# Attention scores of a transformer block: the low part of the keys kept on both halves of the partitions, and the second score product taken over all 128 rows

## The chip, the cores and the metric

One Trainium2 chip, eight cores. Every core runs the same program on its own batch element (512 tokens of 512 features); nothing passes between the cores. The metric is the device time in microseconds of the slowest core. Each core has five instruction streams: PE (matrix products and transposes), DVE, ACT and POOL (elementwise work), and SP, which here only issues DMA transfers. Every stream runs in program order, and a stream waits for another only on a semaphore that the program names.

## What is computed

One block with layer norms that are shifted and scaled by a condition, attention with 8 heads of 64, and a gated feed-forward network of 1408 hidden units. Cut to what matters here:

```
h = layernorm(x) * (1 + ca) + sa
q, k, v = h @ Wq + bq, h @ Wk + bk, h @ Wv + bv          # each 512 x 512, 8 heads of 64
scores  = q @ k.T / sqrt(8)                              # per head, 512 x 512
weights = softmax(scores)
x = x + ga * (concat(weights @ v) @ Wo + bo)
h = layernorm(x) * (1 + cb) + sb
x = x + gb * ((silu(h @ Wgate) * (h @ Wup)) @ Wdown)
```

## The kernel before, in words

All products run in a 32-bit format with reduced precision (fp32r). To keep precision the kernel splits an operand into a high part (what fp32r keeps) and a low part (the rest), and adds the products that matter. Heads are taken in four pairs of two; the queries of a pair are one tile of 128 rows (64 rows for each head) by 512 tokens, and the keys likewise.

**From projection to scores.** The projection of pair p (12 products of 512 columns, L499) ends in a bank. ACT writes the high part, q_hi or k_hi (`proj_hi`, L879), DVE the low part, q_lo or k_lo (`proj_lo`, L1165). For each head w of the pair the score product wants, over 128 rows, the head's own q_hi in its own 64 rows and the same head's q_lo in the other 64 (tile qt), against k_hi in both halves (tile kt). Engines write rows to rows, so for pairs 1 to 3 these tiles are put together by DMA transfers from SBUF to SBUF that SP issues: `spread_q` four of 128 KB (L409, L411), `spread_k` four (L419). Pair 0 has no transfers; ACT and DVE write its parts straight into place.

**The score product.** `scores(h, sts)` fills up to four banks of 128 query rows by 512 keys. The first product (L534) runs over 128 rows and gives (q_hi + q_lo) k_hi; the second (L536) runs over the head's own 64 rows and adds q_hi k_lo. The first products of all blocks of the call come first, then the second ones. For heads 2 to 7 a call with three blocks and a call with one block stand apart, with transposes of the weights between them.

**The order around it.** PE's program is written out by hand: the projections of pairs 0 and 1 and of the queries of pair 2, the values and the scores of heads 0 and 1 come before a loop over heads. In step h of the loop PE transposes the weights of head h (`turn`, L549), multiplies the weights by the values (`pv`, L558 and L559), takes one of the last three projections in steps 0, 1 and 2 (`fill`: keys of pair 2, queries of pair 3, keys of pair 3; the last is cut into two halves) and the scores of head h + 2. Step 0 begins with a wait for the low parts of all values (v_done). ACT takes the exponentials (L897), the high parts of the transposed weights (L903), and reads each tile of feed-forward weights once for its largest value (`look`, L942): two of these stand in step 1, after the last weights of head 1 and ahead of the high part of the queries of pair 3. DVE takes row maxima (L1176), reciprocals, and low parts of weights (L1185) and of values (L1200). POOL divides the weights by their sums (L1505).

**DVE's order before the loop** is: row maxima of head 0, low part of value block 1, the modulation product GB, `proj_lo(1, 1)` (keys of pair 1), `proj_lo(2, 0)` (queries of pair 2), low parts of value blocks 2 and 3, row maxima of head 1.

**SP's order** is: the early loads, `spread_q(1)`, `spread_k(1)`, `spread_q(2)` (which waits for the scores of head 1 as well, because it overwrites the tile of pair 0), the weights Wo, feed-forward tile 0, a bias, tiles 1 and 2, `spread_k(2)`, `spread_q(3)`, `spread_k(3)`, and then feed-forward tiles 3 to 10.

Of the kernel before, what the change touches and what calls it, by code (L numbers as in the profile page):

```python
# [15 lines left out]
F32 = mybir.dt.float32  # L16
BF16 = mybir.dt.bfloat16
R32 = mybir.dt.float32r
I32 = mybir.dt.int32
# [90 lines left out]
def adaln_block(nc, x, cols, b_v, b_o, wmod, w_q, w_k, w_v, w_o, w_ffn, out):  # L110
    with ExitStack() as ctx:
# [26 lines left out]

        ident = sb("ident", [P, P])
        ones = sb("ones", [P, P])  # L140
        neg_half = sb("neg_half", [P, ST])
        small = sb("small", [P, COLS])
        bv_h = sb("bv_h", [D, H])
        c_th = sb("c_th", [P, KT])
        c_silu = sb("c_silu", [P, KT])
        bq_scaled = sb("bq_scaled", [P, PAIRS])
        sg_half = sb("sg_half", [P, MT])
        sgu_half = sb("sgu_half", [P, MT])
# [4 lines left out]
        stats = sb("stats", [P, ST, 6])  # L153
        mv = sb("mv", [P, ST, 2])
        veps = sb("veps", [P, ST])
        rstd = sb("rstd", [P, ST])
        newt = sb("newt", [P, ST])
        shift = sb("shift", [P, ST])
        negmax = sb("negmax", [P, 2, ST])
        ssum = sb("ssum", [P, 2, ST])  # L160
        squares = sb("squares", [P, MT])
        group_max = sb("group_max", [P, 2])
        all_max = sb("all_max", [1, 2])
        big_flag = sb("big_flag", [1, 2], I32)
        rinv = sb("rinv", [P, 2, ST])
        xr = sb("xr", [P, ST, F])
        gate_a = sb("gate_a", [P, F])
        gate_diag = sb("gate_diag", [P, F])


        xn = sb("xn", [P, ST, F])
# [38 lines left out]


        ffn_tile = nbytes([P, 3, F])
        gate_b = over("gate_b", [P, F], F32, place_of["q_lo"])
# [162 lines left out]


        FILL = {0: (2, 1), 1: (3, 0), 2: (3, 1)}
        SPREAD = 4 * 16

        @block.sync
        def _(sp):
# [19 lines left out]
            def spread_q(pair):  # L402

                sp.wait_ge(pj_done, use_of(pair, 0) + 1)
                if pair > 1:

                    sp.wait_ge(s_ready, ST * 2 * (pair - 1))
                for w, own, other in ((0, slice(0, D), slice(D, P)), (1, slice(D, P), slice(0, D))):
                    sp.dma_start(qt[own, pair % 2, w, :].bitcast(F32), q_hi[own, :].bitcast(F32))\  # L409
                        .then_inc(spread[pair][0], 16)  # L410
                    sp.dma_start(qt[other, pair % 2, w, :].bitcast(F32), q_lo[own, :].bitcast(F32))\  # L411
# [75 lines left out]
        def _(pe):  # L487
# [30 lines left out]
            def scores(h, sts):  # L518
                pair, w = h // 2, h % 2
                pb = pair % 2  # L520
                if sts[0] == 0 and w == 0:

                    pe.wait_ge(pj_done, 2 * pair + 2)
                    if pair == 0:
                        pe.wait_ge(k_copied, 1)
                    else:
                        pe.wait_ge(spread[pair][0], SPREAD)
                        pe.wait_ge(spread[pair][1], SPREAD)
# [327 lines left out]
        def _(act):  # L856
# [14 lines left out]
            def proj_hi(pair, qk):  # L871
                act.wait_ge(pj_ready, use_of(pair, qk) + 1)
                bank = pj_bank(pair, qk)
                bias = bq_scaled[:, pair:pair + 1] if qk == 0 else small[:, BK0 + pair:BK0 + pair + 1]
                if pair:
                    if pair > 1:

                        act.wait_ge(spread[pair - 1][qk], SPREAD)
# [50 lines left out]
            def look(m):  # L929

                act.wait_ge(ffn_loaded[m], 16)
                if m == 0:

                    act.wait_ge(mod_prod[SB], 1)
                elif m == LOOKS_BEFORE_WO:

                    act.wait_ge(spread[PAIRS - 1][0], SPREAD)
                    act.wait_ge(spread[PAIRS - 1][1], SPREAD)
                else:

                    act.wait_ge(looked, m)
# [132 lines left out]
        def _(dve):  # L1074
# [81 lines left out]
            def proj_lo(pair, qk):  # L1156
# [1 line left out]
                bank = pj_bank(pair, qk)  # L1158
                bias = bq_scaled[:, pair:pair + 1] if qk == 0 else small[:, BK0 + pair:BK0 + pair + 1]
                if pair:  # L1160
                    if qk == 0 and pair > 1:

                        dve.wait_ge(spread[pair - 1][0], SPREAD)
                    dst, hi = ((q_lo[:, :], q_hi) if qk == 0 else (k_lo[:, pair % 2, :], k_hi))
                    dve.scalar_tensor_tensor(dst, bank, bias, hi[:, :].bitcast(F32), ALU.add, ALU.subtract)\  # L1165
                        .then_inc(pj_done, 1)
                else:
                    for w, own, other in ((0, slice(0, D), slice(D, P)), (1, slice(D, P), slice(0, D))):
                        hi = (qt, kt)[qk][own, 0, w, :].bitcast(F32)
                        dst = qt[other, 0, w, :] if qk == 0 else k_lo[own, 0, :]  # L1170
# [82 lines left out]
            def diagonal(g):  # L1253
                dve.wait_ge(gate_step, 11 if g else 5)
                if g:

                    dve.wait_ge(gate_mm, 1)
# [379 lines left out]
```

## Time and profile before

| what | value |
|---|---|
| time before | 222.5 us, median of 3 runs (222.2 to 222.9) |
| profiled execution, its own time | 221.31 us |
| its span, slowest core (core 3) | 219.5 us (216.1 to 219.5 over the cores) |
| PE busy | 193.6 us, 88% of the span |
| DVE busy | 148.5 us, 68% |
| ACT busy | 111.4 us, 51% |
| POOL busy | 90.5 us, 41% |
| first score products (L534) | 32 |
| second score products (L536) | 32 |
| attention loop over heads | about 55 us to 124 us of the span |

Times in the rows are microseconds from the start of the span of core 3. A row of a timeline is the start, the length and the engine, with line, operation, output, input and count, and in square brackets the idle time ahead of it and what ended that. "SPq" is the issue of a transfer by SP, not the transfer. In the chain of waits each row is a piece of the chain that ended last: start, length, what. A row of a window is the stretch, its length, then busy time and count on PE, PEld (PE's weight loads), DVE, ACT and POOL, then the granted clock, the DMA engines' busy share and GB/s. The granted clock (PEclk) is a share of full speed: 1.00 is 2.4 GHz and 0.50 is 1.2 GHz.

### The profile page before, as it was taken

To read this page: it belongs to the slowest core of one execution; us is meant where nothing else is said; L and a number is where in the kernel's file an instruction comes from. 1 tells how busy PE (TensorE), PEld (TensorE's weight loads), DVE (VectorE), ACT (ScalarE), POOL (GpSimd) and SP (SyncE) were. 2 spreads that over 40 slices of the span, in tenths; PEclk is the share of its full clock that TensorE was granted. 3 is DMA by queue.
4 is the path that set the end of the run, shared out by engine and by line. 5 is a ranking of instruction groups with operands and counts; after the bars stand their busy time and mean duration, and the time that the engine had idled before them with its cause. 6 is when DMAs were issued, how large, how long until landed. Compare 5 with 4: busy or idle time off the path is not lost.

```text
span 219.5 us, 2771 instructions; the slowest of 8 cores (216.1 to 219.5 us)
## 1 busy us (share of the span) xinstructions
PE 193.6 (88%) x994; PEld 157.8 (72%) x994; DVE 148.5 (68%) x256; ACT 111.4 (51%) x215; POOL 90.5 (41%) x82
## 2 busy tenths in 40 slices
PE   6959699999999999999993997992993899999990
PEld 6859587787876767867772775982992688889970
DVE  0785997976889387999789468699452033333475
ACT  2002978652668799999963538550641022223220
POOL 1184606690338578889977012149420000000022
PEclk9967999999999999999997599999599599999998
DMA  4999999314599543799900000000000000000004
GB/s 85 311 288 330 300 309 277 86 33 96 101 287 306 169 97 90 176 305 318 352 6 0 3 0 6 3 0 3 0 0 9 3 0 0 0 0 3 0 0 191
DMA packets 10419, 24.92 MB, mean 114 GB/s; under 512 B 1184, under 2 KB 1184, under 8 KB 10400
## 3 DMA queue, kind: packets, MB, share of 16 engines
q1 hardware_dynamic: 10400, 24.67, 38.0%
q8 instruction: 12, 0.20, 0.4%
q14 instruction: 7, 0.06, 0.1%
HBM read 20.47 MB, written 1.05 MB: 98 GB/s over the span
## 4 chain that ended last, share of the span: by engine, by line
PE 60%; DVE 16%; DMA 9%; issue 5%; ACT 4%; SPq 3%; POOL 1%; DVEq 0%; ACTq 0%
PE banks L797 18%; PE banks L499 8%; DMA w_raw<-w_ffn 6%; PE banks L575 5%; PE banks L549 4%; PE banks L816 4%; PE banks L822 4%; PE banks L536 3%; DMA wmod_stage<-wmod 3%; PE banks L594 3%; PE banks L534 2%; PE banks L509 2%; PE banks L558 2%; PE banks L559 2%; PE banks L644 2%
## 5 line engine op out<-in xcount | busy, mean ns | idle before, releaser
L1505 POOL TENSOR_TENSOR pr<-pr,rinv 128x512 f32<-128x512 f32 x30 | 32.0, 1092 | 20.6 <-DVE rinv L1181 20.3
L797 PE MATMUL banks<-h_hi,w_ff 128*128 128x256 f32 (+1 forms) x136 | 29.0, 338 | 4.9 <-issue 3.8
L797 PE MATMUL banks<-h_lo,w_ff 128*128 128x256 f32 (+1 forms) x136 | 29.2, 342 | 2.0 <-DVE h_lo L1397 2.0
L797 PEld LDWEIGHTS banks<-h_hi,w_ff 128*128 128x128 f32 x136 | 23.1, 208 | 8.2 <-issue 5.9
L797 PEld LDWEIGHTS banks<-h_lo,w_ff 128*128 128x128 f32 x136 | 23.4, 214 | 4.2 <-DVE h_lo L1397 2.2
L1440 DVE SCALAR_TENSOR_TENSOR a_sb<-tanh_sb,banks 128x256 f32<-128x256 f32 (+1 forms) x17 | 8.5, 499 | 26.6 <-ACT tanh_sb L1056 26.0
L897 ACT ACTIVATE pr<-banks,negmax 128x512 f32<-128x512 f32 x32 | 22.0, 694 | 4.2 <-DVE negmax L1176 4.0
L1595 POOL TENSOR_TENSOR xr<-xr,t 128x512 f32<-128x512 f32 x2 | 2.6, 1335 | 51.3 <-DVE t L1431 51.3
L1185 DVE TENSOR_TENSOR pt_lo<-banks,pt_hi 128x512 fp32r<-128x512 f32 x32 | 20.9, 682 | 3.7 <-ACT pt_hi L903 3.7
L1056 ACT ACTIVATE tanh_sb<-banks,sg_half 128x256 f32<-128x256 f32 (+1 forms) x17 | 9.1, 536 | 25.9 <-PE banks L797 25.9
L903 ACT ACTIVATE pt_hi<-banks 128x512 fp32r<-128x512 f32 x32 | 18.8, 605 | 5.0 <-PE banks L549 4.9
L1069 ACT ACTIVATE g_hi<-g 128x256 fp32r<-128x256 f32 (+1 forms) x17 | 8.2, 481 | 24.4 <-DVE g L1443 24.4
L1176 DVE TENSOR_REDUCE negmax<-banks 128x2 f32<-128x1024 f32 x16 | 19.2, 1209 | 0.8 <-PE banks L536 0.8
L549 PEld LDWEIGHTS banks<-ident,pr 128*128 128x128 f32 x128 | 14.3, 140 | 5.7 <-DVE pt_lo L1185 2.5
L1536 POOL TENSOR_SCALAR w_ff<-w_raw 128x1536 fp32r<-128x1536 int32 x11 | 16.6, 1526 | 3.7 <-ACT square_out L942 3.7
L549 PE MATMUL banks<-ident,pr 128*128 128x128 f32 x128 | 17.6, 277 | 0.0
L558 PE MATMUL banks<-pt_hi,v_sb 128*128 128x512 f32 x32 | 14.3, 446 | 3.7 <-DVE pt_lo L1185 3.7
L942 ACT ACTIVATE square_out<-w_raw 128x1536 bf16<-128x1536 int32 x11 | 16.3, 1480 | 1.7 <-DMA w_raw<-w_ffn 1.6
L617 PE MATMUL banks<-ident 128*128 128x128 f32 x96 | 14.0, 311 | 1.7 <-POOL ident L1494 1.7
L1453 DVE TENSOR_TENSOR g_lo<-g,g_hi 128x256 fp32r<-128x256 f32 (+1 forms) x17 | 9.8, 576 | 7.8 <-ACT g_hi L1069 7.8
L822 PE MATMUL banks<-w_ff,g_lo 128*128 128x512 f32 x44 | 12.9, 393 | 2.2 <-DVE g_lo L1453 2.2
L617 PEld LDWEIGHTS banks<-ident 128*128 128x128 f32 x96 | 13.3, 165 | 1.8 <-POOL ident L1494 1.7
(144 smaller groups left out, 402.8 us busy)
## 6 DMA issues: line engine op xcount, KB each, us to landing
w_raw<-w_ffn SPq DMA_DIRECT2D x11, 768.0 KB, 14.0
wmod_stage<-wmod SPq DMA_DIRECT2D x4, 1024.0 KB, 15.8
wmod_stage<-wmod SPq DMA_DIRECT2D x4, 512.0 KB, 9.2
kt<-k_hi SPq DMA_DIRECT2D x12, 128.0 KB, 2.3
xr<-x SPq DMA_DIRECT2D x4, 256.0 KB, 5.3
wq_stage<-w_q SPq DMA_DIRECT2D x2, 512.0 KB, 12.7
wk_stage<-w_k SPq DMA_DIRECT2D x2, 512.0 KB, 15.8
wv_stage<-w_v SPq DMA_DIRECT2D x2, 512.0 KB, 16.1
```

The costliest lines, as they stand in the source:

```text
L499: mm = pe.matmul(bank, lhs, rhs, start=(i == 0), stop=(i == 3 * KT - 1))
L549: mm = pe.transpose(TB[n % 2][:, st * P:(st + 1) * P], pr[:, h % 2, st, j * P:(j + 1) * P], ident[:, :])
L558: pe.matmul(pv_bank(h), lhs, pt_hi[:, j, :], start=(j == 0), stop=False)
L617: pe.transpose(PVB[:, 0:P], ident[:, :], ident[:, :])
L797: mm = pe.matmul(bank, lhs, (h2_lo if part == 1 else h2_hi)[:, k, t0:t1], start=(n == 0), stop=(n == KT * parts - 1))
L822: mm = pe.matmul(Y[s], ring(g_lo, i)[:, cols_], w_ff[m][:, 2, :], start=False, stop=last)
L897: act.activation(pr[:, h % 2, st, :], SC[st], ACT.Exp, bias=negmax[:, h % 2, st:st + 1], scale=1.0, accum_out=ssum[:, h % 2, st:st + 1]).t ...
L903: act.activation(pt_hi[:, j, :], TB[n % 2], ACT.Copy).then_inc(pt_hi_done, 1)
L1176: dve.tensor_reduce(negmax[:, h % 2, st:st + 2], psum[:, st:st + 2, :], AXX, ALU.max, negate=True)\
L1185: dve.tensor_tensor(pt_lo[:, j, :], TB[turn_pos(h, j) % 2], pt_hi[:, j, :].bitcast(F32), ALU.subtract).then_inc(pt_lo_done, 1)
L1505: pool.tensor_tensor(row_, row_, rinv[:, h % 2, st:st + 1].to_broadcast([P, S]), ALU.mult)\
L1536: pool.tensor_scalar(w_ff[m][:, :, :], w_raw[m][:, :, :], -ZERO_POINT, 1.0, ALU.add, ALU.mult)\
```

## The change

Pair 0 stays as it was. For pairs 1 to 3:

- k_lo is no longer written by DVE in place. DVE writes the low part of queries and of keys into one shared staging tile, qk_lo (formerly q_lo), and `spread_k` issues eight transfers instead of four: four of k_hi as before and four that put each head's low part of the keys on both halves of the partitions. The semaphore of the keys counts to 8 * 16.
- The shared tile brings two waits in DVE's `proj_lo`: the low part of keys waits until the query transfers of the same pair have landed, and the low part of queries of pairs 2 and 3 waits until all eight key transfers of the pair before have landed.
- The second score product takes the same 128-row tile of queries as the first, against the doubled k_lo: (q_hi + q_lo) k_lo. Both products of a block now stand together, block after block.
- To make room, small tiles are put into one tile, gate_diag shares the place of gate_a, and stats that of negmax, ssum and rinv; `diagonal(1)` waits for the last readers of gate_a.

```diff
-        q_lo = sb("q_lo", [P, S], R32)
-        k_lo = sb("k_lo", [P, 2, S], R32)
+        qk_lo = sb("qk_lo", [P, S], R32)
+        k_lo = sb("k_lo", [P, 2, 2, S], R32)
...
-        SPREAD = 4 * 16
+        SPREAD = (4 * 16, 8 * 16)
...
             def spread_k(pair):
                 for w, own in ((0, slice(0, D)), (1, slice(D, P))):
                     for dst in (slice(0, D), slice(D, P)):
                         sp.dma_start(kt[dst, pair % 2, w, :].bitcast(F32), k_hi[own, :].bitcast(F32))\
+                            .then_inc(spread[pair][1], 16)
+                        sp.dma_start(k_lo[dst, pair % 2, w, :].bitcast(F32), qk_lo[own, :].bitcast(F32))\
                             .then_inc(spread[pair][1], 16)
...
                 for st in sts:
+                    rows = slice(st * P, (st + 1) * P)
                     if h:
                         pe.wait_ge(exp_done, ST * (h - 1) + st + 1)
-                    pe.matmul(SC[st], qt[:, pb, w, st * P:(st + 1) * P], kt[:, pb, w, :], start=True, stop=False)
-                for st in sts:
-                    pe.matmul(SC[st], qt[own, pb, w, st * P:(st + 1) * P], k_lo[own, pb, :], start=False, stop=True)\
-                        .then_inc(s_ready, 1)
+                    pe.matmul(SC[st], qt[:, pb, w, rows], kt[:, pb, w, :], start=True, stop=False)
+                    if pair:
+                        pe.matmul(SC[st], qt[:, pb, w, rows], k_lo[:, pb, w, :], start=False, stop=True)\
+                            .then_inc(s_ready, 1)
+                if pair == 0:
+                    for st in sts:
+                        pe.matmul(SC[st], qt[own, pb, w, st * P:(st + 1) * P], k_lo[own, pb, 0, :], start=False,
+                                  stop=True).then_inc(s_ready, 1)
...
             def proj_lo(pair, qk):
                 if pair:
-                    if qk == 0 and pair > 1:
-                        dve.wait_ge(spread[pair - 1][0], SPREAD)
-                    dst, hi = ((q_lo[:, :], q_hi) if qk == 0 else (k_lo[:, pair % 2, :], k_hi))
-                    dve.scalar_tensor_tensor(dst, bank, bias, hi[:, :].bitcast(F32), ALU.add, ALU.subtract)\
+                    if qk:
+                        dve.wait_ge(spread[pair][0], SPREAD[0])
+                    elif pair > 1:
+                        dve.wait_ge(spread[pair - 1][1], SPREAD[1])
+                    dve.scalar_tensor_tensor(qk_lo[:, :], bank, bias, (q_hi, k_hi)[qk][:, :].bitcast(F32), ALU.add,
+                                             ALU.subtract)\
                         .then_inc(pj_done, 1)
```

## Rows read from the trace of the kernel before

**Rows 1.** Chain of waits, from 53 us: start, length, what.
```profile
53.13 0.91 PE banks L534 x4
54.04 1.14 PE banks L536 x4
55.24 0.46 SPq L409
...
60.00 13.30 DMA w_raw<-w_ffn
73.34 1.37 issue
74.90 0.58 ACT q_hi L879
75.50 0.76 DVE q_lo L1165
76.31 1.67 PE banks L499 x6
```

**Rows 2.** Timeline of DVE from 50 us.
```profile
50.16 0.75 DVE L1165 SCALAR_TENSOR_TENSOR k_lo<-banks,small,k_hi 128x512 fp32r<-128x512 f32 x1
50.82 0.74 DVE L1165 SCALAR_TENSOR_TENSOR q_lo<-banks,bq_scaled,q_hi 128x512 fp32r<-128x512 f32 x1
51.48 0.68 DVE L1200 TENSOR_TENSOR v_sb<-banks,v_sb 128x512 fp32r<-128x512 f32 x1
53.80 0.69 DVE L1200 TENSOR_TENSOR v_sb<-banks,v_sb 128x512 fp32r<-128x512 f32 x1 [1.64 <-ACT v_sb L918]
```

**Rows 3.** Timeline of PE at the loop's first transposes.
```profile
55.10 1.09 PE L549 MATMUL banks<-ident,pr 128*128 128x128 f32 x8
```

**Rows 4.** Timeline of SP's issues.
```profile
50.93 2.34 SPq L419 DMA_DIRECT2D kt<-k_hi  x4
...
57.63 1.12 SPq L397 DMA_DIRECT2D wo_stage<-w_o  x2
...
66.56 2.98 SPq L419 DMA_DIRECT2D kt<-k_hi  x4
```

**Rows 5.** DMA issues 40 to 60, then 66 to 70: count, KB, us to landing.
```profile
kt<-k_hi SPq DMA_DIRECT2D x4, 128.0 KB, 2.3
...
kt<-k_hi SPq DMA_DIRECT2D x4, 128.0 KB, 7.1
```

**Rows 6.** Chain of waits, scores of head 4 and transposes about them.
```profile
77.98 0.69 PE banks L534 x3
78.68 0.89 PE banks L536 x3
79.57 1.02 PE banks L549 x8
...
80.83 0.43 PE banks L536
...
91.20 0.87 PE banks L549 x8
```

**Rows 7.** Weight loads grouped by line: busy and mean ns, then idle before.
```profile
L559 PEld LDWEIGHTS banks<-pt_lo,v_sb 128*128 128x128 f32 x32 | 6.3, 198 | 0.9
```

**Rows 8.** PE after an idle stretch (timeline), and two stretches at low clock (windows).
```profile
119.99 0.79 PE L558 MATMUL banks<-pt_hi,v_sb 128*128 128x512 f32 x1 [3.65 <-DVE pt_lo L1185]
...
119.99:125.20 5.21, 5.21 (x12) 4.12 (x13) 3.48 (x9) 2.29 (x3) 0.00 (x0) 0.50 0.01 3
170.84:176.30 5.46, 5.46 (x13) 4.24 (x13) 0.00 (x0) 0.00 (x0) 0.00 (x0) 0.50 0.01 3
```

**Rows 9.** ACT's timeline in steps 0 and 1, and the window of steps 3 to 5.
```profile
62.04 1.08 ACT L903 ACTIVATE pt_hi<-banks 128x512 fp32r<-128x512 f32 x2 [2.22 <-PE banks L549]
...
73.32 1.49 ACT L942 ACTIVATE square_out<-w_raw 128x1536 bf16<-128x1536 int32 x1 [1.55 <-DMA w_raw<-w_ffn]
...
82.90:106.50 23.60, 23.50 (x133) 17.62 (x132) 21.73 (x32) 22.89 (x51) 20.36 (x19) 1.00 0.82 239
```

More of the change, by code:

```diff
@@ L140, in adaln_block @@
         ones = sb("ones", [P, P])
-        neg_half = sb("neg_half", [P, ST])
-        small = sb("small", [P, COLS])
-        bv_h = sb("bv_h", [D, H])
[L144 to L148, printed above, removed]
+        small_names = {"neg_half": ST, "small": COLS, "c_th": KT, "c_silu": KT, "bq_scaled": PAIRS, "sg_half": MT,
+                       "sgu_half": MT, "veps": ST, "rstd": ST, "newt": ST, "shift": ST, "squares": MT,
+                       "group_max": 2, "all_max": 2}
+        narrow = sb("narrow", [P, sum(small_names.values())])
+        narrow_at, first = {}, 0
+        for name, n in small_names.items():
+            narrow_at[name] = narrow[:, first:first + n]
+            first += n
+        neg_half, small, c_th, c_silu = (narrow_at[n] for n in ("neg_half", "small", "c_th", "c_silu"))
+        bq_scaled, sg_half, sgu_half = (narrow_at[n] for n in ("bq_scaled", "sg_half", "sgu_half"))
+        veps, rstd, newt, shift = (narrow_at[n] for n in ("veps", "rstd", "newt", "shift"))
+        squares, group_max, all_max = narrow_at["squares"], narrow_at["group_max"], narrow_at["all_max"][0:1, :]
+        bv_h = sb("bv_h", [D, H])
         modc = sb("modc", [P, KINDS, KT])
@@ L152, in adaln_block @@
         gate_col = sb("gate_col", [P, 2, KT])
-        stats = sb("stats", [P, ST, 6])
         mv = sb("mv", [P, ST, 2])
[L155 to L158, printed above, removed]
+        big_flag = sb("big_flag", [1, 2], I32)
         negmax = sb("negmax", [P, 2, ST])
         ssum = sb("ssum", [P, 2, ST])
[L161 to L164, printed above, removed]
         rinv = sb("rinv", [P, 2, ST])
+        stats = over("stats", [P, ST, 6], F32, place_of["negmax"])
         xr = sb("xr", [P, ST, F])
         gate_a = sb("gate_a", [P, F])
-        gate_diag = sb("gate_diag", [P, F])
+        gate_diag = over("gate_diag", [P, F], F32, place_of["gate_a"])
         xn = sb("xn", [P, ST, F])
@@ L212, in adaln_block @@
         ffn_tile = nbytes([P, 3, F])
-        gate_b = over("gate_b", [P, F], F32, place_of["q_lo"])
+        gate_b = over("gate_b", [P, F], F32, place_of["qk_lo"])
         bo_bc = over("bo_bc", [P, F], F32, place_of["Wv_lo"] + ffn_tile)
@@ L410, in spread_q @@
                         .then_inc(spread[pair][0], 16)
-                    sp.dma_start(qt[other, pair % 2, w, :].bitcast(F32), q_lo[own, :].bitcast(F32))\
+                    sp.dma_start(qt[other, pair % 2, w, :].bitcast(F32), qk_lo[own, :].bitcast(F32))\
                         .then_inc(spread[pair][0], 16)
@@ L526, in scores @@
                     else:
-                        pe.wait_ge(spread[pair][0], SPREAD)
-                        pe.wait_ge(spread[pair][1], SPREAD)
+                        pe.wait_ge(spread[pair][0], SPREAD[0])
+                        pe.wait_ge(spread[pair][1], SPREAD[1])
                 own = slice(0, D) if w == 0 else slice(D, P)
                 for st in sts:
+                    rows = slice(st * P, (st + 1) * P)
                     if h:
                         pe.wait_ge(exp_done, ST * (h - 1) + st + 1)
-                    pe.matmul(SC[st], qt[:, pb, w, st * P:(st + 1) * P], kt[:, pb, w, :], start=True, stop=False)
-                for st in sts:
-                    pe.matmul(SC[st], qt[own, pb, w, st * P:(st + 1) * P], k_lo[own, pb, :], start=False, stop=True)\
-                        .then_inc(s_ready, 1)
+                    pe.matmul(SC[st], qt[:, pb, w, rows], kt[:, pb, w, :], start=True, stop=False)
[6 more added lines that the diff above has]
+                                  stop=True).then_inc(s_ready, 1)
             def turn(h, j):
@@ L876, in proj_hi @@
                     if pair > 1:
-                        act.wait_ge(spread[pair - 1][qk], SPREAD)
+                        act.wait_ge(spread[pair - 1][qk], SPREAD[qk])
                     act.activation((q_hi, k_hi)[qk][:, :], bank, ACT.Identity, bias=bias, scale=1.0)\
@@ L935, in look @@
                 elif m == LOOKS_BEFORE_WO:
-                    act.wait_ge(spread[PAIRS - 1][0], SPREAD)
-                    act.wait_ge(spread[PAIRS - 1][1], SPREAD)
+                    act.wait_ge(spread[PAIRS - 1][0], SPREAD[0])
+                    act.wait_ge(spread[PAIRS - 1][1], SPREAD[1])
                 else:
@@ L1169, in proj_lo @@
                         hi = (qt, kt)[qk][own, 0, w, :].bitcast(F32)
-                        dst = qt[other, 0, w, :] if qk == 0 else k_lo[own, 0, :]
+                        dst = qt[other, 0, w, :] if qk == 0 else k_lo[own, 0, 0, :]
                         d = dve.scalar_tensor_tensor(dst, bank[own, :], bias[own, :], hi, ALU.add, ALU.subtract)
@@ L1255, in diagonal @@
                 if g:
-                    dve.wait_ge(gate_mm, 1)
+                    dve.wait_ge(wo_scaled, 2)
+                    dve.wait_ge(bo_scaled, 1)
                 for f in range(KT):
```

## The prediction, made before the changed kernel ran

> **What bounds the kernel now.** I read the chain of waits first, then the timelines of DVE, SP and ACT at the places where the edit touches them, then the windows for busy time and clock. In the chain, PE works without a break up to the scores of head 1, which end at 55.2. From there to 73.3 the chain goes over SP's issues and a load of feed-forward weights, which ACT's second look in step 1 waits for; behind it come the high part of the pair-3 queries on ACT, its low part on DVE, and PE's next projection at 76.3 [rows 1]. PE itself is busy in nearly all of this stretch. In steps 3 to 5 of the loop PE is busy for 23.5 of 23.6 us, but ACT for 22.9 and DVE for 21.7 as well [rows 9]: three engines near their limit, so what PE saves there can be passed on only as far as ACT has idle time, 0.7 us.
>
> **The saving on PE.** Among 128-row products of 512 columns the pace is 0.23 us: three first products take 0.69. The three 64-row products behind them take 0.89, so 0.20 more; a single 64-row product takes 0.43 where 0.23 is the pace, again 0.20. Eight transposes behind 64-row products take 1.02, and 0.87 where they follow 128-row products: 0.15 for the way back [rows 6]. So each change from 128 to 64 rows and back costs 0.35, each head has two, and six heads (2 to 7) change: 12 x 0.35 = 4.2 us of PE time. The bounds are 0 (the new product keeps its extra time for another reason) and 4.2 (all of it goes and all of it is paid out).
>
> That full-height products can follow each other at 0.23 although each loads its weights anew is in the rows too: a load of 128 by 128 takes 198 ns [rows 7], and with it in the open the pace of the three first products would be 0.43. A rule speaks against the saving. The Trainium skill (TensorE: Matmul & The Clock Gate, Part 3, "The mechanism") lists that a weight load runs beside a matmul in flight only when their row groups differ. By that rule every 128-row product would pay its load, the saving would be 0 and the sum that of rival D below; the pace of 0.23 with its load of 198 ns does not agree with it, so D gets a small chance only.
>
> **The new wait on DVE, and what is queued behind it.** DVE's low part of the pair-2 queries ran at 50.82, straight after the low part of the pair-1 keys at 50.16. Now it writes the tile that the key transfers of pair 1 are still reading, so it has to wait for all eight of them, and these start only when the keys' low part is done. SP issued the four old ones from 50.93 in 2.34 us, 0.585 each [rows 4]; the eighth of eight starts 7 x 0.585 = 4.1 us after the first, at 55.0, and lands 2.3 later [rows 5], at 57.3. Neither the eight issues nor the wait are in the trace, so bounds: with the landing at once behind the first issue, DVE stops for about 2.4 us; with the 7.1 that such a transfer took in a full queue [rows 5], until 62.1. I take 57.3, since the queue is empty in that stretch as in the row with 2.3.
>
> Behind the waiting instruction stand the low parts of value blocks 2 and 3 and the row maxima of head 1. The former ran at 51.48 and 53.80 [rows 2]. In sequence after 57.3, at the 0.66 us by which these operations follow each other [rows 2], value block 3 starts at 58.6 and is done at 59.3. PE's loop begins with a wait for it; PE came there at 55.10 [rows 3]. PE therefore stands idle from about 55.2 to 59.3: +4.2 us. The row maxima move by 4.5 and ACT's exponentials with them; PE needs those only for the scores of head 2, behind its own transposes and a projection.
>
> **The clock behind that gap.** In the trace PE stood for 3.65 us before 119.99, and from there the granted clock was 0.50 (1.2 GHz) for 5.2 us, with 12 products in that time; after another stop, 5.46 us at 0.50 with 13 [rows 8]. At the pace of 0.23 twelve products take 2.8. A gap of 4.2 us is longer than these, so I charge the same loss, 5.2 - 2.8 = 2.4. PE is then 6.6 us late. Bounds: 0 if the clock stays up, 2.8 by the second stretch (5.5 less half of it).
>
> **SP's order.** The transfers of pair-2 queries were issued from 55.24, when the scores of head 1 were done [rows 1]; now they also wait for the low part, done at 57.3 + 0.75 = 58.1, so they and all that follows (Wo from 57.63 [rows 4], feed-forward tiles 0 to 2) move by 2.9. The load that ended at 73.3 then ends at 76.2, since the queue was empty before and is full after.
>
> **Where it meets ACT.** ACT stood for PE for 2.22 us before 62.04, so from there it follows PE. Up to its last weights of head 1 PE saves three changes (both of head 2, one of head 3), 1.05: ACT is 6.6 - 1.05 = 5.55 late. Then its two looks: before, it stood 1.55 for the second [rows 9]. Now it comes there at 73.3 - 1.55 + 5.55 = 77.3, after the load's 76.2, so the wait of 1.55 is gone and ACT is 5.55 - 1.55 = +4.0 late. The DVE low part of the pair-3 queries, 75.50 before [rows 1], comes at 79.5. It waits anew, for the eight key transfers of pair 2: these started at 66.56 [rows 4], now some 6.4 later at 73.0, the eighth issued at 77.1 and landed at 79.4 if the loads have drained by then. That is just in time. PE is behind by 4.6 in step 2, its own work being the later of the two.
>
> **From step 2 on.** PE has four more heads, 8 changes, 2.8 us. In steps 3 to 5 ACT has 0.7 of idle time [rows 9], and I let 0.6 of all this be paid out. The feed-forward tiles 3 to 10 come some 6 us later and are not needed until much later. The other low parts find their transfers landed: the pair-3 keys' low part comes about 7 us after the pair-3 queries' one and needs four issues and a landing, 1.8 + 2.3. Moved small tiles and diagonal(1)'s waits on POOL work of steps 1 and 3 cost nothing, as that work lies tens of us ahead; if not, diagonal(1) would delay only the second gate.
>
> **Sum.** +4.2 (stall) + 2.4 (clock) - 1.05 (heads 2 and 3) - 1.55 (ACT's old wait for the load, now covered) = +4.0; - 0.6 after that = +3.4. On the profiled execution, whose own time is 221.3 around a span of 219.5, that is 224.7. The median of the runs stands 1.2 above that execution, so I forecast 225.9, and the rivals' times are set against the median, 222.5, in the same way.
>
> **The rivals.**
>
> A, faster: the eight transfers do not delay PE. For that they must have landed by about 53.2, so that DVE's three operations end before 55.1. It speaks for it that 57.3 rests on SP's pace of issue alone; against it, four issues alone end at 53.27 [rows 4]. If it were so, loads and ACT's look keep their times, the saving before 73.3 goes into the wait for the load, and the later 2.8 is paid out in part (0.6) or wholly: 222.5 - 0.6 = 221.9 to 219.7, about 221.3. It decides at 53.2.
>
> B, the clock stays up through the gap. PE is 4.2 late, ACT 3.2 at its looks; then the load at 76.2 rules, +2.9, less 0.6: +2.3, 224.8. For it: the fall needs a stop as long as those of the trace, and ours may be a little shorter. Against it: the stop of the trace was 3.65 [rows 8] and ours is 4.2.
>
> C, the key transfers of pair 2 land late, behind the feed-forward loads. Issued until 77.1, at 7.1 to landing as the four before [rows 5], they end at 84.2 and DVE holds the pair-3 queries until then: 84.2 - 79.5 = +4.7 more, +8.1, 230.6. For it: that row is of the same transfers. Against it: their start moves by 6.4 and the loads' end by only 2.9, so the queue is nearly drained.
>
> D, the second products save nothing, since the new one keeps a time of 0.43 from a load in the open or from another cause: 4.0 + 1.05, nothing paid later, +5.0: 227.5. Against it: the three first products in 0.69 [rows 6].
>
> E, all of the saving is paid out, since ACT and DVE are busy only at PE's rate: +4.0 - 2.8 = +1.2, 223.7. Against it: ACT's idle time of 0.7 in steps 3 to 5.
>
> **How the numbers follow.** Chances: the forecast 0.53, A 0.07, B 0.13, C 0.12, D 0.05, E 0.10. A change under 0.3%, 0.7 us, can't be told from none; that is 221.8 to 223.2. Faster: A for the most part, 0.06. Same: the rest of A and a mild end of B and E, 0.05. Slower: 0.89. The range from 223.5 to 229.5 holds the forecast, B, D and E, and leaves out A and most of C.
>
> **What would show it.** Right: the first L549 of the loop begins near 59.3 with an idle time put down to DVE's value parts; the granted clock is 0.50 for about 5 us from there; eight key transfers issued in about 4.7 us; the look on ACT without its DMA wait; a pair of score products at 0.46 and no 0.43 among them; ACT near 97% busy in steps 3 to 5. Wrong: an uninterrupted PE at 55, a clock of 1.00 behind the gap, a DVE wait of several us at the low part of the pair-3 queries, or steps 3 to 5 shorter than before by 2 us and more.

## The result and the profile after

The changed kernel takes 229.2 us (median of 4 runs, 227.4 to 230.5) against 222.35 for the kernel before (4 runs, 221.8 to 222.9): slower by the ratio 1.0295 [1.0238, 1.0353], +6.8 us. Repeated on another chip it was 227.8 against 220.8, ratio 1.0304 [1.0253, 1.0354]. The forecast was 225.9 (+3.4), the range 223.5 to 229.5. The direction and the place are right; half of the loss is not in the sum. That 229.2 still lies inside the range, by 0.3, is luck: the range was drawn to hold the forecast and the rivals B, D and E, and most of rival C, which names the second wait that came, was left outside.

The eight cores begin the stretch of the edit at times 2.2 to 2.4 us apart, in both kernels, before any changed instruction has run. So I read moments on every core from one event that the edit does not touch: the start of DVE's low part of the pair-1 keys (50.16 in [rows 2], 51.02 on the same core now). On the second chip and later some cores ran a whole execution at a granted clock of about 0.82 whatever the kernel; the table leaves out cores below 0.885. It holds medians over the rest, in us after that event, worked out from the timelines of the cores:

```
kernel (cores)                          loop's first  low part   high part  low part   low part   last value
                                        transposes    k pair 2   q pair 3   q pair 3   k pair 3   product
before (8)                                   4.94       15.62      23.23      23.93      32.70      70.52
after (8)                                    9.53       23.07      29.90      32.28      39.77      77.21
after, repeated (8)                          9.52       23.39      30.21      32.37      39.84      77.19
own tile (4)                                 4.95       15.27      23.34      24.04      36.50      73.59
own tile, 64 rows (8)                        4.94       15.62      23.20      23.90      38.22      75.58
shared tile, 64 rows (6)                     9.52       23.86      31.42      32.84      41.02      78.47
own tile, ffn load late (4)                  4.94       15.28      23.07      23.78      32.02      68.93
own tile, 64 rows, ffn load late (4)         4.93       15.61      23.84      24.55      33.87      71.45
before, ffn load late (4)                    4.93       15.61      23.26      23.97      32.68      70.52
after, ffn load late (2)                     9.52       23.45      30.27      31.54      39.23      76.26
after, PE kept busy (4)                      9.52       19.85      26.74      31.92      40.97      78.05
own tile, both loads late (8)                4.94       15.28      22.11      22.81      30.82      67.86
before, both loads late (8)                  4.94       15.62      23.18      23.89      32.69      70.38
```

Before and after differ by 6.7 at the last value product of the attention; from there to the end both take 95.8. The whole loss lies in the stretch that the prediction spoke of.

**The first stop.** The timeline of DVE in the kernel after, core 3 (start, duration, instruction; in brackets the idle time before it and its releaser), answers to [rows 2]:

```profile
51.02 0.74 DVE L1172 SCALAR_TENSOR_TENSOR qk_lo<-banks,narrow,k_hi 128x512 fp32r<-128x512 f32 x1
58.47 0.75 DVE L1172 SCALAR_TENSOR_TENSOR qk_lo<-banks,narrow,q_hi 128x512 fp32r<-128x512 f32 x1 [6.71 <-DMA k_lo<-qk_lo]
59.14 1.28 DVE L1208 TENSOR_TENSOR v_sb<-banks,v_sb 128x512 fp32r<-128x512 f32 x2
...
83.58 0.75 DVE L1172 SCALAR_TENSOR_TENSOR qk_lo<-banks,narrow,q_hi 128x512 fp32r<-128x512 f32 x1 [3.37 <-DMA k_lo<-qk_lo]
```

The two low parts that were 0.66 apart are now 7.45 apart. What DVE waits for stands in the timeline of SP on the same core, against four issues in [rows 4]: eight from 51.78, the last at 56.05, one each 0.61; and in the DMA issues of 51 to 57 us (count, KB, us to landing) the landing is 2.3, as in [rows 5].

```profile
51.78 0.46 SPq L417 DMA_DIRECT2D kt<-k_hi  x1
...
56.05 0.58 SPq L419 DMA_DIRECT2D k_lo<-qk_lo  x1
```
```profile
k_lo<-qk_lo SPq DMA_DIRECT2D x4, 128.0 KB, 2.3
```

PE's timeline, to be held against [rows 3]: the value parts release the transposes at 60.47, 9.45 after the keys' low part instead of 4.94.

```profile
60.47 1.59 PE L555 MATMUL banks<-ident,pr 128*128 128x128 f32 x8 [2.68 <-DVE v_sb L1208]
...
68.73 0.39 PE L535 MATMUL banks<-kt,qt 128*128 128x512 f32 x1
68.96 0.40 PE L538 MATMUL banks<-k_lo,qt 128*128 128x512 f32 x1
69.19 0.39 PE L535 MATMUL banks<-kt,qt 128*128 128x512 f32 x1
69.42 0.39 PE L538 MATMUL banks<-k_lo,qt 128*128 128x512 f32 x1
...
84.38 1.19 PE L499 MATMUL banks<-hT_hi,Wk_hi 128*128 128x512 f32 x4 [1.51 <-DVE qk_lo L1172]
```

**The clock.** The windows (us, busy time with counts of PE, PEld, DVE, ACT and POOL, granted clock, DMA share, GB/s) show 0.50 behind that stop, as [rows 8] has it behind other stops, but for 6.60 us; and steps 3 to 5 next to the window of [rows 9]:

```profile
61.00:67.60 6.60, 6.60 (x24) 5.73 (x23) 4.61 (x11) 3.76 (x10) 3.13 (x4) 0.50 0.73 172
90.10:113.60 23.50, 22.39 (x135) 17.99 (x134) 21.83 (x32) 22.91 (x52) 20.13 (x19) 1.00 0.80 227
```

With the moments of its fall and rise it was at 0.50 for 6.8 us on seven of the cores. On core 0, the slowest in this execution, it was there from 60.2 to 70.4, 10.2 us; its last value product comes 0.9 later after the common event than that of core 3, which is a part of why its span is 226.2 and that of core 3 is 224.3 (the rest is that the event itself comes 1.2 later).

**The saving.** The four score rows above begin 0.23 apart, first and second products in turn; no 0.43 stands among them as in [rows 6]. The Trainium skill (TensorE: Matmul & The Clock Gate, Part 3, "The mechanism") lists that a weight load overlaps a matmul in flight only when the row groups differ, and says just above its list that a load into the background weight buffer is pulled ahead as well. Here both use all 128 rows and the pace is 0.23, so the trace does not agree with the first as a limit; which buffer the loads go to no run shows.

**The second stop.** The last rows in the fences of DVE and PE above show it: the low part of the pair-3 queries waits 3.37 us for the eight key transfers of pair 2, and PE's next projection 1.51 us for that. Those transfers, issued from 74.81 to 79.07, land later than the first eight, since on this core they share the DMA engines with feed-forward loads (DMA issues of 74 to 82 us):

```profile
k_lo<-qk_lo SPq DMA_DIRECT2D x4, 128.0 KB, 3.9
```

Seven of the eight cores have this second wait, of 1.6 to 3.4 us; on core 1 the transfers had landed in time. On most cores it is not feed-forward loads that made it. On cores 0, 2, 4 and 7 the first seven transfers land after 2.2 to 2.6 us, as in an empty queue, and only the last one after 3.9 to 4.1 (core 5: 2.9 to 3.3, and 4.0). In these five executions one load of 16 KB of instructions, on a queue of its own, starts while the last transfer is under way. On core 2 (the four k_lo transfers, then the DMA queues of 79 to 82 us):

```profile
DMA to landing us min/median/max: 2.3/2.4/4.1
```
```profile
q8 instruction: 1, 0.02, 2.4%
```

That load runs there from 79.95 to 81.11; all other data is through by 80.3, and the last four pieces of 2 KB follow from 81.09 to 81.90. On cores 1 and 6 the instruction load came later, at 83.0 and 84.1, behind the transfers, and their last value product comes at 75.5 and 75.2; on the other six it comes at 77.0 to 78.2, though the high part of the pair-3 queries is at 29.9 on all of them but core 0. So this part of the loss hangs on when a load of instructions falls. No edit moved it alone; that rests on these rows.

The chain of waits (start, us, what) of core 0, now the slowest, goes over both groups of transfers, where that of core 3, the slowest before, went over ACT's wait for a load [rows 1]:

```profile
57.34 2.36 DMA k_lo<-qk_lo
...
60.45 1.29 DVE v_sb L1208 x2
...
81.29 4.05 DMA k_lo<-qk_lo
...
85.44 0.76 DVE qk_lo L1172
86.24 1.65 PE banks L499 x6
```

### The profile page after: what moved, and what is told of

It is laid out like the page before. It is cut to its first block, busy times and chain, and to the rows that moved or that the text cites. A ratio compares the mean times of both kernels' runs of the same rounds, so it can differ in the third digit from the quotient of the medians.

```text
span 226.2 us, 2786 instructions; the slowest of 8 cores (221.4 to 226.2 us)
## 1 busy us (share of the span) xinstructions
PE 197.1 (87%) x994; PEld 165.0 (73%) x994; DVE 149.2 (66%) x256; ACT 111.0 (49%) x215; POOL 92.2 (41%) x82
## 4 chain that ended last, share of the span: by engine, by line
PE 49%; DVE 22%; ACT 10%; DMA 6%; issue 6%; SPq 5%; POOL 2%; DVEq 0%; ACTq 0%
PE banks L803 20%; PE banks L499 4%; PE banks L822 4%; PE banks L828 4%; DMA wmod_stage<-wmod 3%; PE banks L600 3%; PE banks L555 3%; DMA k_lo<-qk_lo 3%; DVE pt_lo L1193 2%; ACT pr L903 2%; PE banks L509 2%; DVE wmod_stage L1130 2%; SPq L417 2%; PE banks L650 2%; SPq L419 2%
## 5 line engine op out<-in xcount | busy, mean ns | idle before, releaser
L1514 POOL TENSOR_TENSOR pr<-pr,rinv 128x512 f32<-128x512 f32 x30 | 32.5, 1107 | 26.1 <-DVE rinv L1189 25.8
L555 PEld LDWEIGHTS banks<-ident,pr 128*128 128x128 f32 x128 | 15.1, 146 | 9.8 <-DVE pt_lo L1193 4.2
L555 PE MATMUL banks<-ident,pr 128*128 128x128 f32 x128 | 18.7, 286 | 3.9 <-DVE v_sb L1208 2.9
L1062 ACT ACTIVATE tanh_sb<-banks,narrow 128x256 f32<-128x256 f32 (+1 forms) x17 | 9.1, 536 | 26.0 <-PE banks L803 26.0
L623 PE MATMUL banks<-ident 128*128 128x128 f32 x96 | 15.7, 336 | 1.7 <-POOL ident L1503 1.7
L623 PEld LDWEIGHTS banks<-ident 128*128 128x128 f32 x96 | 15.0, 181 | 1.9 <-POOL ident L1503 1.7
L1462 DVE TENSOR_TENSOR g_lo<-g,g_hi 128x256 fp32r<-128x256 f32 (+1 forms) x17 | 11.1, 653 | 7.8 <-ACT g_hi L1075 7.8
```

Source lines behind the costliest of these rows:

```text
L555: mm = pe.transpose(TB[n % 2][:, st * P:(st + 1) * P], pr[:, h % 2, st, j * P:(j + 1) * P], ident[:, :])
L623: pe.transpose(PVB[:, 0:P], ident[:, :], ident[:, :])
L1514: pool.tensor_tensor(row_, row_, rinv[:, h % 2, st:st + 1].to_broadcast([P, S]), ALU.mult)\
```

## The experiments

My theory after the result: the loss is the two waits of DVE on the shared staging tile and the clock behind the first, less what the products save. The edits below separate the tile from the products and the waits from each other.

**Own tile for the keys.** The low part of the keys gets a tile of its own in memory that is free by then. The low part of the queries no longer waits for the key transfers of the pair before, nor that of the keys for the query transfers of its own pair; each waits only for the transfers that read its own tile. The full-height products and the eight transfers stay.

```
+        k_low = over("k_low", [P, S], R32, place_of["a_hi"] + 3 * nbytes([P, S]))
...
-                        sp.dma_start(k_lo[dst, pair % 2, w, :].bitcast(F32), qk_lo[own, :].bitcast(F32))\
+                        sp.dma_start(k_lo[dst, pair % 2, w, :].bitcast(F32), k_low[own, :].bitcast(F32))\
...
-                    if qk:
-                        dve.wait_ge(spread[pair][0], SPREAD[0])
-                    elif pair > 1:
-                        dve.wait_ge(spread[pair - 1][1], SPREAD[1])
-                    dve.scalar_tensor_tensor(qk_lo[:, :], bank, bias, (q_hi, k_hi)[qk][:, :].bitcast(F32), ALU.add,
+                    if pair > 1:
+                        dve.wait_ge(spread[pair - 1][qk], SPREAD[qk])
+                    dve.scalar_tensor_tensor((qk_lo, k_low)[qk][:, :], bank, bias, (q_hi, k_hi)[qk][:, :].bitcast(F32), ALU.add,
```

> The changed kernel, but the low part of the keys is staged in a tile of its own (over the last quarter of a_hi, which is free until the last pair), so that neither of DVE's two new waits exists; eight key transfers and the 128-row second products stay. Theory (the loss is the two waits behind the shared tile and the clock's fall behind the first; the products save 0.35 us for each change of height): the loop's first transposes come 4.9 us after DVE's low part of the pair-1 keys, as before (9.5 in the changed kernel), no stretch at clock 0.50 there, and the kernel is faster than before by about 1 us: 220.8 to 221.8. Rival (the eight transfers themselves, by SP's issue time and their place ahead of the feed-forward loads, or the products cost the time): 224 to 229.

Measured: the two runs that compare took 224.6 and 226.8, ratio 1.0225 [1.0077, 1.0372], which is the rival's range; 3.1 slower than before at the last value product. The loop starts at 4.95 as before and the clock stays up there: so much the theory had right. But it expected the loss to go with the waits, and it did not. The timeline of PE (core 0) and the waits of 50 to 95 us (core 4; total, times, longest) of this kernel show what came in its place:

```profile
78.64 0.47 PE L536 MATMUL banks<-kt,qt 128*128 128x512 f32 x1 [3.14 <-DMA k_lo<-k_low]
```
```profile
PE banks L536 <- DMA k_lo<-k_low: 3.2, 1, 3.2
...
ACT square_out L949 <- DMA w_raw<-w_ffn: 1.4, 1, 1.4
```

Now PE itself stops 3.1 to 4.1 us, at the scores of head 4, for the key transfers of pair 2, and on three of four cores the clock falls to 0.50 behind it. They stand in the queue behind feed-forward loads: between 60 and 82 us on core 0 they took 6.6 us to land.

```profile
k_lo<-k_low SPq DMA_DIRECT2D x4, 128.0 KB, 6.6
```

So there is a third limit, hidden in the kernel after by its own lateness: eight transfers behind loads are late for head 4, whichever tile they come from.

**Own tile, second products at 64 rows.** As above, and the second products go back to the half height that they had, reading their half of the doubled tile, all second ones behind all first ones (height and order go back together, here and below). The transfers stay doubled.

```
+                for st in sts:
+                    pe.matmul(SC[st], qt[own, pb, w, st * P:(st + 1) * P], k_lo[own, pb, w if pair else 0, :],
+                              start=False, stop=True).then_inc(s_ready, 1)
```

> As the run with the keys' own staging tile, but the second products run over 64 rows again and stand behind all first products, as before; the eight transfers stay. Theory: what is left against the kernel before is four more issues per pair, which push the feed-forward loads by 0.4 us: 222.3 to 223.0, so the products alone are worth 1 to 1.5 us. Rival (the transfers cost): 224 and more. If the products save nothing, this run and the one with 128 rows are equal within 0.4.

Measured: 226.2 and 226.9; 75.58 at the last value product, 2.0 behind the own tile with full-height products. The 64-row products bring no wait of their own; PE waits 1.6 to 3.8 us for the same transfers, so here too the time is the rival's.

**Shared tile, second products at 64 rows.** The changed kernel with that same edit of the products alone.

> The changed kernel with its shared staging tile, its two waits and eight transfers, but with 64-row second products behind all first ones, as before. Theory: the waits cost more than the changed kernel shows, since the saving is gone: 2 to 3 us over it, 231 to 232. Rival (the 128-row products are what costs): near the kernel before, 222 to 225.

Measured: 229.3 in the one run that compares, less than expected but far from the rival's 222 to 225; 78.47 against 77.21 at the last value product. The products are worth 1.3 us with the shared tile and did not cause the loss: without them it is larger.

**PE kept busy through the first stop.** The changed kernel with 34 transposes whose results nobody reads, put into the gap ahead of the loop. It adds this work and a wait for a low part that has been written by then.

```
+WARM_STALL = 34
...
+                    pe.wait_ge(pj_done, 4)
+                    keep_warm(WARM_STALL)
```

> The changed kernel with 34 transposes of the identity on PE (into a free bank) in the gap before the loop; all waits stay. Theory (of the loss some 3 us are the clock's fall behind the gap): the granted clock stays 1.00 from the scores of head 1 on, the loop starts as late as in the changed kernel (9.5 us after the low part of the pair-1 keys), and the time falls by 2 to 3.5: 225.7 to 227.2. Rival (the fall of the clock is covered by ACT and DVE, which are late anyway): same as the changed kernel, 228.5 to 230.

Measured: 234.0 to 238.1, with most cores below the bound of 0.885, so no time that compares. Repeated on another chip:

> The changed kernel with 34 transposes of the identity on PE in the gap before the loop, again, to be set beside the changed kernel on the same chip. Theory: no stretch at clock 0.50 behind the gap; the low part of the pair-2 keys comes 19.5 to 20 us after that of the pair-1 keys (23.1 in the changed kernel, 15.6 before); the wait for the pair-2 key transfers grows by a part of that, and 1.5 to 4 us of the span come back. Rival (the clock's fall is covered by the second wait and by ACT and DVE): equal to the changed kernel within 1 us.

Measured: 233.5 to 237.2, again with most cores below that bound; four cores of the profiled execution were not, and they answer the question. Core 2, timeline and windows of PE:

```profile
57.24 3.93 PE L624 MATMUL banks<-ident 128*128 128x128 f32 x34
...
61.87 1.09 PE L556 MATMUL banks<-ident,pr 128*128 128x128 f32 x8 [0.69 <-DVE v_sb L1210]
...
85.04 2.01 PE L500 MATMUL banks<-hT_hi,Wk_hi 128*128 128x512 f32 x4 [3.94 <-DVE qk_lo L1174]
```
```profile
62.00:70.00 8.00, 8.00 (x48) 6.97 (x49) 6.99 (x14) 5.30 (x14) 4.08 (x4) 1.00 0.79 189
86.00:88.00 2.00, 2.00 (x6) 1.61 (x5) 1.16 (x3) 0.00 (x0) 1.88 (x3) 0.50 0.89 193
```
```profile
DVE qk_lo L1174 <- DMA k_lo<-qk_lo: 12.7, 2, 6.8
...
PE banks L500 <- DVE qk_lo L1174: 3.9, 1, 3.9
```

The last fence holds the waits of 50 to 95 us. With the clock at 1.00 behind the stop the pair-2 keys' low part comes 3.2 earlier (19.85 against 23.07; 3.5 against the repeat on the same chip), so the fall costs 3.2 there. Yet the last value product comes at 78.05, no earlier than 77.21: DVE's second wait is 5.9 (12.7 less 6.8) where the kernel after had 3.4 at most in its first profile and 4.5 in its repeat, PE's is 3.9 where core 3 had 1.5, and the clock falls there instead. The transfers that start earlier meet the feed-forward loads: on core 2 they take 6.1 us to land (median). The clock's fall is covered whole by that second wait, and my term for the clock stands in no sum of this kernel where that wait is there.

A trap lies here. The spans of these four cores, 217.8 to 221.3, are shorter than those of the kernel after. The reason is the stretch from the last value product to the end, 90.45 instead of 95.8. In it the kernel after stops before a product of the second feed-forward group with nothing that it waits for (2.33 us on core 2 of the repeat), and the kernel with the 34 transposes has no such stop:

```profile
175.15 1.44 PE L803 MATMUL banks<-h_hi,w_ff 128*128 128x512 f32 x3 [2.33 <-issue]
```

The edit touches nothing there. Whoever had compared spans would have put this to the clock at the loop.

**The third limit: the load order.** The own tile, with the load of feed-forward tile 2 issued behind the key transfers of pair 2 instead of ahead of them.

```
+            spread_k(2)
             sp.wait_ge(mod_prod[CB], 1)
             load_ffn(2)
-            spread_k(2)
```

> The changed kernel with the keys' low part staged in a tile of its own (no new wait on DVE), and feed-forward tile 2 issued behind the key transfers of pair 2 instead of ahead of them. In the run with the own tile alone PE stood 3.1 to 4.1 us at the scores of head 4 for the key transfers of pair 2, which waited in the DMA queue behind the feed-forward loads. Theory (the doubled transfers themselves cost only where they land behind those loads): the wait at the scores of head 4 is gone or under 1 us, the clock stays up there, and the kernel is 1 to 3 us faster than the kernel before. Rival (more transfers cost time by SP's issues and by contention wherever they stand, so moving the load only moves the wait): not faster than before.

Measured: 68.93 at the last value product, 1.6 earlier than before and 4.7 earlier than the own tile alone. PE's wait at head 4 is 0 to 0.7; ACT still waits 0.5 to 2.3 for its load at the second look. In time the ratio is 0.9806 [0.9607, 1.0006], which does not decide. The same order with the kernel before is the control:

> The kernel before, with feed-forward tile 2 issued behind the key transfers of pair 2. A control: both theories expect no difference from before within 0.5 us, except that ACT's second look, which stood up to 2 us for its load, may stand a little less.

Measured: 70.52, to the hundredth that of before; ratio 0.995 [0.9826, 1.0075]. The order alone is worth nothing where there are four transfers and no new wait. And with the changed kernel:

> The changed kernel with feed-forward tile 2 issued behind the key transfers of pair 2; its shared tile and its waits stay. Theory: the wait of DVE's low part of the pair-3 queries for those transfers (2 to 3 us on most cores) shrinks to under 1 us, and about 1.3 us come back: 1 to 1.5 us faster than the changed kernel, still 4 to 5.5 slower than before, because the first stall and its clock remain. Rival (the second wait is off the path): equal to the changed kernel within 0.5.

Measured: no time that compares, and two cores for the moments, 75.38 and 77.15 at the last value product, inside the 75.2 to 78.2 of the kernel after: that the order alone gives anything back here is not shown. On the first the transfers landed within 2.4 us and the low part of the pair-3 queries follows its high part by 0.79, 0.7 being its pace without a wait; on the second an instruction load fell among them, the longest took 3.5, and it follows by 1.76. So the second wait is nearly gone where nothing disturbs the landing, and the load that was moved does not decide it. And the own tile with 64-row products under the late load:

> As the run with the own tile and the late load, but with 64-row second products behind all first ones, as in the kernel before. It measures the products alone. Theory: 1 to 2.5 us slower than the same kernel with 128-row products, and equal to the kernel before within 0.7. If the 128-row products save nothing: equal to that run within 0.4.

Measured: 71.45 against 68.93 with full-height products, 2.5 us; but PE still waits 0.7 to 1.1 for the transfers on three of the four cores here, and on one of four (0.7) there. The one core without a wait stands at 70.47.

**Repeat of the changed kernel, and a version that is to beat both.** Run once more, on another chip, with 19 runs of the kernel before beside it:

> The changed kernel unchanged, beside the others on the same chip. Both theories: 6 to 7.5 us slower than the kernel before, DVE's two waits for key transfers (6.7 us, and 0 to 3 us) as in its first profile.

Measured: 227.8, ratio 1.0304 [1.0253, 1.0354], and the same moments as in the first profile within 0.35. The second wait is there on all eight cores, 1.9 to 4.5 us.

The version has the own tile, and both the second half of Wo and feed-forward tile 2 behind the key transfers of pair 2:

```
-            load_w(3)
+            load_w(3, (0,))
...
+            spread_k(2)
+            load_w(3, (1,))
             sp.wait_ge(mod_prod[CB], 1)
             load_ffn(2)
-            spread_k(2)
```

> The changed kernel with a tile of its own for the keys' low part, and both the second half of Wo and feed-forward tile 2 issued behind the key transfers of pair 2. Theory: the wait at the scores of head 4 is gone, and ACT's second look, which still stood 0.5 to 2.3 us for its load in the run with only tile 2 moved, stands under 0.5; from the low part of the pair-1 keys to the last product of weights and values 67 to 68.5 us (70.5 before), and 2 to 3 us faster than the kernel before. Rival (ACT and DVE take all that PE saves): within 1 us of the kernel before.

Measured: 219.3, ratio 0.9932 [0.9902, 0.9961]; 67.86 at the last value product. In the waits of 48 to 95 us none of PE, ACT or DVE for a DMA is left on five cores. ACT has 0.3 and 0.7 on cores 0 and 2, PE 0.4 on core 0 and on core 6, the longest:

```profile
PE banks L537 <- DMA k_lo<-k_low: 0.6, 1, 0.6
```

So it is faster than both kernels: than the one before by 1.5 us, 0.7%, with the whole interval below 1, and not by the 2 to 3 us expected. Its control is the kernel before with the same order of loads:

> The kernel before with the same two loads issued behind the key transfers of pair 2: how much of the gain of the run above belongs to the order of the loads alone. Both theories: ACT's wait at its second look (0 to 2.2 us in the kernel before) goes, 0.3 to 0.8 us faster than before.

Measured: 220.1, ratio 0.9972 [0.9941, 1.0003], and 70.38, 0.14 earlier than before. So the gain of 2.5 us at the last value product is that of the full-height products with their doubled transfers, once hardly anything waits for those. All small tiles that were moved for the change, and the waits of `diagonal(1)`, stand in this version too, so they are not the loss. Of these 2.5 the median span keeps 2.0 (214.6 against 216.6) and the time, which is that of each run's slowest core, 0.9. In the profiled execution the three slowest cores (0, 5 and 6, 217.3 to 217.5) are those that begin the stretch latest, at 52.3 to 52.4, the five others (213.1 to 215.1) at 50.4 to 51.4: that scatter lies ahead of the edit, and a run's time is that of a core which began late.

## Why the prediction was right in part, and which steps failed

**The saving on PE: right in its pace, short in what was paid.** The change of height is gone from six heads at 0.23 a product, and rival D with it. Of the 4.2 the forecast let 1.65 be used before or paid out later. The runs put it at 1.3 with the shared tile, 2.0 with the own tile, 2.5 where the load waits are gone too: what it is worth depends on what waits beside it, and the edits changed height and order together. Rival E is out: from the pair-3 keys' low part to the last value product 0.4 came back (+7.1 to +6.7), as ACT at 22.91 of 23.50 us let expect. That 1.7 of the 4.2 never showed even in the best version is left open; ACT's share is a reason that was only argued.

**The stall: right.** +4.2 said, +4.6 measured; transfers spaced 0.61 instead of 0.585, landing 2.3 as taken. Rival A is out.

**The clock: mechanism right, size low, and not a term to add.** It stood at 0.50 for 6.8 us on seven cores where 5.2 was taken, and for 10.2 on core 0; B is out. The cost at the pair-2 keys is 3.2 by the run with PE kept busy, not 2.4. But that run gave nothing back at the end. The sum added a delay to a stretch whose end is set by a later wait.

**ACT's old wait for the load, -1.55: failed.** I took a credit of 1.55 from the timeline of one core, and it was the one on which ACT stood longest. The waits of ACT on the other seven cores, before, say:

```profile
ACT square_out L942 <- DMA w_raw<-w_ffn: 0.7, 1, 0.7
```

That is core 1; core 2 has 0.2, core 7 has 1.0, and cores 0, 4, 5 and 6 have none. There was little to cover: the high part of the pair-3 queries came +6.7 late, not +4.0 (+5.2 on core 3, where the credit was there to take). The load itself, whose arrival was put at 76.2, did not decide.

**The pair-2 key transfers "just in time": failed.** The sum had them landed at 79.4 for a need at 79.5 and charged nothing. The low part came +8.3 late instead of +4.0, of which 1.7 is this wait, and the prediction's own sign of being wrong, a DVE wait of several us at this place, was seen: 1.6 to 3.4 us on seven cores. The condition that it set, loads drained by then, held on cores 0, 2, 4 and 7; there seven of eight landings were 2.2 to 2.6, as taken, and the last was 3.9 to 4.1 with one load of instructions beside it. On core 3 feed-forward loads were still in the queue and the landings took 3.6 to 4.4, and on core 1, with neither, "just in time" was right to the letter. A margin of 0.1 had no room for either. This is rival C in part: its place is right and its time, 230.6, is nearer to the 229.2 than the forecast's, but its reason holds on core 3 and its price of 4.7 from a landing of 7.1 stands against 1.7 measured. With the own tile the transfers start earlier and meet the loads, and that cost 3.1 to 4.1 us of PE: the first stall hid this.

**From there on.** The late queries did not hold ACT, and step 2 caught 1.3 up (7.5 instead of 8.8 from the low queries to the low keys), which I had at 0. One place of the sum does not hold together in itself: it put PE at +4.6 in step 2 as the later of the two, and then added up from ACT's +4.0.

So +4.6 (stall) + 2.9 (clock and what goes with it until the pair-2 keys) - 0.8 (to the high part of the pair-3 queries) + 1.7 (second wait) - 1.3 (step 2) - 0.4 (steps 3 to 5) = +6.7, each term the change from one column of the table to the next. Against it the forecast had +4.2, +2.4, -2.6 (a part of it earlier on the way), 0, 0 and -0.6. Its 3.3 too little are the credit of ACT's wait and the saving counted with it (1.8), the second wait (1.7, of which step 2 gave 1.3 back), the clock (0.5), the stall (0.4) and steps 3 to 5 (0.2).

## What to carry to other kernels

A staging tile that two writers share makes each reader's landing time, issues included, a wait of the next writer and of all that is queued behind it on that engine: count the transfers times their pace of issue, and add a landing with room in it (here 2.3 us in an empty queue, 4 where a load of instructions fell beside the last one, 6.6 behind loads). Waits in a row hide one another: taking away the first (the clock, the shared tile) may only lengthen the next, so read a change by moments along the path on every core, and not by spans. Small transfers that somebody waits for go ahead of large loads that nobody needs yet; here that order was worth nothing by itself, and it was what let the other change pay.

## What the runs showed of the hardware that was not expected

- Eight transfers of 128 KB each from one SP cost 0.61 us apiece to issue, and landed 2.3 us after the issue in an empty queue, 3.6 to 4.4 with the end of a load beside them (core 3) and 6.6 behind loads (own tile, core 0): the difference between no wait and a stop of PE.
- One load of 16 KB of instructions on the DMA engines held the last of the eight transfers to 3.9 to 4.1 us where the seven before it took 2.2 to 2.6 (cores 0, 2, 4 and 7 of the kernel after), and DVE waited for that one.
- With 34 transposes that nobody reads in one gap of PE the granted clock stood at 1.00 behind it, where it stood at 0.50 for 6.6 us without them; on the core shown it fell to 0.50 behind the next stop, of 3.9 us, instead (core 2).
- The stop of PE of 2.3 to 3.1 us without a releaser in the second feed-forward group is there in before, after and the best version, on all eight cores, and absent in the kernel whose PE program is 34 transposes longer. In each of these executions a load of 16 KB of instructions starts 0.0 to 0.4 us into the stop, which ends 1.3 to 1.6 us after that load does (core 3 of the kernel before: PE stands from 168.0 to 170.8, the load starts at 168.2 and takes 1.2). Whose instructions they are the profile does not say; that PE waits for them is the likely reading and not shown by an edit.
